# Eleven key and value units dealt from the third layer to the fourth, with the base products of the router ahead of them

**Profiler page.** How to read it: one execution, slowest core, us unless ns; L and a number is a source line. 1 busy time by engine, 2 the same in 40 slices (tenths; PEclk the granted TensorE clock), 3 DMA queues, 4 the chain that set the end, 5 groups by cost and what they waited for, 6 DMA issues and landing times. The chain is left out here.

```text
span 1893.0 us, 29094 instructions
## 1 busy us (share of the span) xinstructions
PE 1814.6 (96%) x10418; PEld 1531.7 (81%) x10418; DVE 1331.0 (70%) x2790; ACT 650.5 (34%) x1773; POOL 627.3 (33%) x423
## 2 busy tenths in 40 slices
PE   7999999999999999998998997889889999999998
PEld 6888889889988889886875663675778888888886
DVE  5666676666666676666537866687688888888886
ACT  3312222222212222124025755651343343334333
POOL 5523322233223332233141004363334333333331
PEclk9999999999999999999999997899999999999999
DMA  4101111111101111110010001200101110111011
GB/s 171 53 10 52 50 52 48 51 48 51 40 10 50 48 51 48 52 64 23 12 45 20 1 26 56 73 12 12 45 23 45 34 33 23 44 33 33 33 34 45
DMA packets 29879, 78.44 MB, mean 41 GB/s; under 512 B 3856, under 2 KB 10704, under 8 KB 29424
## 3 DMA queue, kind: packets, MB, share of 16 engines
q1 hardware_dynamic: 29808, 77.50, 12.2%
HBM read 75.39 MB, written 2.10 MB: 41 GB/s over the span
## 5 line engine op out<-in xcount | busy, mean ns | idle before, releaser
L637 POOL TENSOR_TENSOR l0x_comb<-l0x_neg,l0x_bias 128x1024 f32<-128x1024 f32 x32 | 76.5, 2390 | 427.6 <-DVE l0x_probs L1002 305.3
L900 ACT ACTIVATE l0x_probs_t<-bank 128x512 f32<-128x512 f32 x32 | 19.1, 597 | 540.6 <-PE bank L753 540.6
L2840 POOL TENSOR_TENSOR l3x_q<-l3x_q,l3x_cross 128x512 f32<-128x512 f32 x64 | 89.7, 1407 | 199.9 <-DVE l3x_q L1771 199.9
L36 PE MATMUL bank<-l0x_w_v_hi,ctx_hi 128*128 128x256 f32 x512 | 145.0, 283 | 0.0
L37 PE MATMUL bank<-l0x_w_v_lo,ctx_hi 128*128 128x256 f32 x512 | 144.9, 283 | 0.0
L38 PE MATMUL bank<-l0x_w_v_hi,ctx_lo 128*128 128x256 f32 x512 | 144.9, 283 | 0.0
L886 ACT ACTIVATE l0x_probs<-l0x_probs,l0x_top 128x129 f32<-128x129 f32 x256 | 99.4, 390 | 60.6 <-DVE l0x_top L1006 60.6
L3022 ACT ACTIVATE l3x_probs<-l3x_probs,l3x_top 128x128 f32<-128x128 f32 x256 | 99.1, 388 | 37.5 <-DVE l3x_top L3101 37.4
L629 POOL TENSOR_TENSOR l0x_w_qk_lo<-l0x_raw_qk,l0x_w_qk_hi 128x1024 fp32r<-128x1024 f32 x31 | 75.0, 2421 | 111.0 <-ACT l0x_w_qk_hi L893 111.0
L36 PE MATMUL bank<-l0x_qin_hi,l0x_w_qk_hi 128*128 128x512 f32 x256 | 106.1, 415 | 3.1 <-DVE l0x_qin_lo L1137 1.6
L36 PE MATMUL bank<-l3x_qin_hi,l3x_w_q_hi 128*128 128x512 f32 x256 | 106.0, 414 | 3.1 <-PEq L121 3.1
(11 more groups left out here) (465 smaller groups left out, 5262.5 us busy)
## 6 DMA issues: line engine op xcount, KB each, us to landing
l0x_raw_qk<-L_qk_dram SPq DMA_DIRECT2D x31, 512.0 KB, 5.1
l0x_raw_v<-L_v_dram SPq DMA_DIRECT2D x16, 512.0 KB, 5.1
l0x_raw_o<-L_o_dram SPq DMA_DIRECT2D x16, 512.0 KB, 5.7
l3x_raw<-L_q_dram SPq DMA_DIRECT2D x16, 512.0 KB, 3.5
l3x_raw<-L_o_dram SPq DMA_DIRECT2D x16, 512.0 KB, 3.4
kv_raw<-L_kv_dram SPq DMA_DIRECT2D x8, 512.0 KB, 3.5
l0x_ctx_raw<-ctx_t_dram SPq DMA_DIRECT2D x4, 512.0 KB, 6.2
x<-x_dram SPq DMA_DIRECT2D x8, 256.0 KB, 8.1
```

The source lines that it names most:

```text
L36: pe.matmul(out, lhs[0], rhs[0], start=start, stop=False)
L637: pool.tensor_tensor(comb[:, :, :], neg[:, :, :], bias[:, j:j + 1, :].to_broadcast([P, B, P]), ALU.add).then_inc(comb_ready, 1)
L900: act.activation(probs_t[:, 0:BH, :], bank[6][:, :].rearrange("p (b n) -> p b n", b=BH), ACT.Copy).then_inc(t_act, 1)
L2840: pool.tensor_tensor(dst[:, part], dst[:, part], cross[n][:, :], ALU.add).then_inc(rotated, 1)
```

**Starting point.**

| | us |
|---|---|
| median of 3 runs (lowest to highest) | 1893.92 (1893.58 to 1894.19) |
| profiled execution, its own time | 1894.75 |
| its span | 1893.0 |
| TensorE busy in the span | 1814.6 (96%) |
| VectorE busy | 1331.0 (70%) |
| ScalarE busy | 650.5 (34%) |
| GpSimd busy | 627.3 (33%) |
| one key unit, start to start in the timeline | 2.72 |
| one value unit, start to start | 1.44 |
| base product of one batch with its expert product, start to start | 4.29 |

**Task.**

```python
def _L2_xattn_ref(x, channel_map, conv_w, bn_gamma, bn_beta):   # "mix"
    ...
    crucial_features = crucial_channels * x                      # 0/1 mask from channel_map
    subcrucial_features = subcrucial_channels * x
    c_max = jnp.max(crucial_features, axis=1, keepdims=True)
    c_avg = jnp.mean(crucial_features, axis=1, keepdims=True) * (C / k)
    s_max = jnp.max(subcrucial_features, axis=1, keepdims=True)
    s_avg = jnp.mean(subcrucial_features, axis=1, keepdims=True) * (C / (C - k))
    ...                                                          # 7-tap conv, norm over batch, sigmoid
    return crucial_features * A_S1 + subcrucial_features * A_S2

def _L2_ffn_ref(x, W_base, b_base, W_router, lora_A, lora_B):    # "route"
    ...
    probs = jax.nn.softmax(xf @ W_router.T, axis=-1)
    topk_p, topk_i = jax.lax.top_k(probs, TOP_K)
    topk_p = topk_p / jnp.sum(topk_p, axis=-1, keepdims=True)
    w = jnp.sum(jax.nn.one_hot(topk_i, n_experts, dtype=xf.dtype) * topk_p[..., None], axis=1)
    h = jnp.einsum('td,erd->ter', xf, lora_A)
    lora_out = jnp.einsum('ter,eor,te->to', h, lora_B, w) * SCALING
    base = x @ W_base.T + b_base
    return base + lora_out.reshape(x.shape[:-1] + (W_base.shape[0],))

def _L3_xattn_ref(query, key, value, mask, wq, wk, wv, wo, curr_seq_pos):
    ...
    q = (query @ wq)...                                          # 32 heads of 128
    k = (key @ wk)...                                            # 8 groups; key = value = ctx_4096
    v = (value @ wv)...
    q = _apply_rope(q, curr_seq_pos)
    k = _apply_rope(k, curr_seq_pos)
    ...                                                          # softmax attention
    return out.transpose((0, 2, 1, 3)).reshape(bs, sq, N_Q_HEADS * D_V) @ wo
...
x = x + _L0_xattn_ref(_layernorm(x), ...); x = x + _L0_ffn_ref(_layernorm(x), ...)
x = x + _L1_xattn_ref(_layernorm(x), ...); x = x + _L1_ffn_ref(_layernorm(x), ...)
x = x + _L2_xattn_ref(_layernorm(x), ...); x = x + _L2_ffn_ref(_layernorm(x), ...)
x = x + _L3_xattn_ref(_layernorm(x), ctx_4096, ctx_4096, ...); x = x + _L3_ffn_ref(_layernorm(x), ...)

```

**Change tried.** It deals the same 48 units anew. Before the router's products, 11 units are made instead of 13; in the router 9 instead of 13, and now behind the first three base products instead of ahead of them; at the layer's end 3 instead of 8. The fourth layer's norm block makes 11 instead of 3, and 3 more stand between it and the first query projection. GpSimd's low half of item 5 moves from the end of the second layer behind the roots of the third. ScalarE's sums stand ahead of more of its drains, and one batch's sum goes to VectorE (`SUMS` 5 to 4). In the router the high half of item 8 and two drains no longer stand ahead of the exponential; item 10 is split in the fourth layer.

```diff
@@ -1837,7 +1837,7 @@
         pool.memset(self.ones[:, :], 1.0).then_inc(self.ones_done, 1)
         for b in range(B):
             self.norm.root(pool, b)
-        for i in range(6):
+        for i in range(5):
             self.ahead.low(pool, i)
 
 
@@ -2132,7 +2132,7 @@
 
     TAPS, PAD, KINDS, SETS = 7, 3, 4, 2
     LAG = 3
-    SUMS = 5
+    SUMS = 4
     E, R, TOP_K, SCALING = 8, 16, 2, 2.0
     TRIO = (range(0, 3), range(3, 6), range(6, 8))
 
@@ -2220,6 +2220,7 @@
             self.norm.root(pool, b)
             if b >= BH:
                 others(b - BH)
+        ahead.low(pool, 5)
         for b in range(BH, B):
             others(b)
         ahead.low(pool, 6)
@@ -2250,10 +2251,9 @@
         for b in range(B):
             pool.wait_ge(core.xn_done, B * self.norm2.n + b + 1)
             pool.tensor_tensor(core.x[:, b, :], core.x[:, b, :], self.bias[:, :], ALU.add).then_inc(self.biased, 1)
+        ahead.join(pool, 2)
         ahead.low(pool, 9)
-        ahead.join(pool, 4)
-        ahead.low(pool, 10)
-        ahead.join(pool, 7)
+        ahead.join(pool, 9)
 
 
     def turn(self, pe, b):
@@ -2292,7 +2292,7 @@
         core, bank, ahead, KINDS, SETS = self.core, self.core.bank, self.ahead, self.KINDS, self.SETS
         for b in range(1, B):
             self.turn(pe, b)
-            if b in (2, 4, 5):
+            if b in (2, 4):
                 ahead.multiply(pe, 1)
         ahead.multiply(pe, 5)
         pe.wait_ge(self.stat_done, 1)
@@ -2301,7 +2301,7 @@
             mm = pe.transpose(bank[0][0:KINDS * B, c * P:(c + 1) * P],
                               self.stat[:, c, :, :].rearrange("p k b -> p (k b)"), core.ident[:, :])
         mm.then_inc(self.stat_full, 1)
-        ahead.multiply(pe, 3)
+        ahead.multiply(pe, 2)
         pe.wait_ge(self.z_done, 1)
         product(pe, bank[1][0:SETS * B, :], [self.pick[:, :]], [self.acc[:, :]], True, True).then_inc(self.z_full, 1)
         pe.wait_ge(self.const_done, 2)
@@ -2329,10 +2329,10 @@
             self.turn_again(pe, b)
             self.logits(pe, b - 1)
         self.logits(pe, B - 1)
-        ahead.multiply(pe, 13)
         pe.wait_ge(self.base_loaded, 32)
         for b in range(3):
             self.base_product(pe, b)
+        ahead.multiply(pe, 9)
         for half in range(2):
             pe.wait_ge(self.h_done, half + 1)
             for y in range(BH):
@@ -2346,7 +2346,7 @@
                 self.base_product(pe, b)
             product(pe, bank[3 + b % 3][:, :], [self.ht[:, b * P:(b + 1) * P]], [self.w_b[:, :]], False, True
                     ).then_inc(self.o_full, 1)
-        ahead.multiply(pe, 8)
+        ahead.multiply(pe, 3)
 
 
     def fill(self, act, b):
@@ -2382,20 +2382,20 @@
             if b in (5, 6):
                 self.sums(act, 0, b - 5)
         self.fill(act, B - 1)
-        ahead.drain(act, 1)
-        for b in range(2, 5):
-            self.sums(act, 0, b)
-        ahead.drain(act, 1)
-        ahead.high(act, 6)
-        for b in range(5, B):
+        self.sums(act, 0, 2)
+        self.sums(act, 0, 3)
+        for b in range(BH, B):
             self.sums(act, 0, b)
             ahead.drain(act, 1)
+            if b == BH + 1:
+                ahead.high(act, 6)
         for b in range(self.SUMS):
             self.sums(act, 1, b)
             if b == 1:
                 ahead.drain(act, 1)
+        ahead.drain(act, 1)
         ahead.high(act, 7)
-        ahead.drain(act, 3)
+        ahead.drain(act, 1)
         act.wait_ge(self.tanh_in, 1)
         act.activation(self.z[:, :], self.z[:, :], ACT.Tanh, scale=0.5).then_inc(self.tanh_out, 1)
         ahead.drain(act, 1)
@@ -2411,20 +2411,18 @@
             if b >= 1:
                 self.fill_again(act, b - 1)
         self.fill_again(act, B - 1)
-        ahead.high(act, 8)
-        ahead.drain(act, 2)
         act.wait_ge(self.exp_in, 1)
         act.activation(self.p[:, :, :], self.p[:, :, :], ACT.Exp).then_inc(self.exp_out, 1)
         ahead.drain(act, 1)
+        ahead.high(act, 8)
+        ahead.drain(act, 5)
         ahead.high(act, 9)
-        ahead.drain(act, 8)
-        ahead.high(act, 10)
-        ahead.drain(act, 2)
+        ahead.drain(act, 3)
         for half in range(2):
             act.wait_ge(self.t_full, half + 1)
             act.activation(self.ht[:, half * HALF:(half + 1) * HALF], self.core.bank[half][:, :], ACT.Copy
                            ).then_inc(self.t_done, 1)
-        ahead.drain(act, 8)
+        ahead.drain(act, 3)
 
 
     def take_crucial(self, dve, b):
@@ -2730,12 +2728,16 @@
             sp.dma_start(raw_q[:, :, :, :], dram["L3_q"][0, :, :, :, :]).then_inc(raw_loaded, 16)
 
         def first_high(act):
-            ahead.drain(act, 3)
+            ahead.drain(act, 1)
+            ahead.high(act, 10)
             act.wait_ge(raw_loaded, 16)
             act.activation(w_q[0][0][:, :, :, :], raw_q[:, :, :, :], ACT.Copy).then_inc(raw_hi, 1)
+            ahead.drain(act, 8)
             ahead.high(act, 11)
+            ahead.drain(act, 2)
 
         def first_low(pool):
+            ahead.low(pool, 10)
             pool.wait_ge(raw_hi, 1)
             pool.tensor_tensor(w_q[0][1][:, :, :, :], raw_q[:, :, :, :], as_f32(w_q[0][0][:, :, :, :]), ALU.subtract
                                ).then_inc(raw_ready, 1)
@@ -2744,7 +2746,7 @@
         with ExitStack() as ctx1:
             xn = core.sb(ctx1, "l3x_xn", [P, B, D])
             norm_stage(core, xn, qin, first_loads, first_high, first_low, banks=6,
-                       pe_first=lambda pe: ahead.multiply(pe, 3))
+                       pe_first=lambda pe: ahead.multiply(pe, 11))
 
         ffn.norm.claim()
         v, cross = sb("v", [P, B, P]), [sb("cross0", [P, HALF]), sb("cross1", [P, HALF])]
@@ -3039,7 +3042,7 @@
                         act.activation(heads[j // 2][0][:, j % 2, half * HALF:(half + 1) * HALF], bank[6 + half][:, :],
                                        ACT.Copy).then_inc(h_hi, 1)
 
-                ahead.drain(act, 5)
+                ahead.drain(act, 8)
                 split_high(1, raw_q[:, :, :, :], w_q[1], 0)
 
                 def turn(g, first, last):
```

**Predicted.** TensorE was taken to set the end except in short waits, with the same 48 units kept. -7.6 us before the router, +5 in it and +6.8 behind it gave +4.2 us, 1898 us, between 1889.5 and 1903.

**Effect.** The edit cost 0.64% of the run time.

| | before | after |
|---|---|---|
| median, us | 1893.92 (5 runs) | 1908.6 (5 runs) |
| lowest to highest, us | 1892.11 to 1894.22 | 1903.07 to 1909.37 |
| ratio, 95% interval | | 1.0064 [1.0053, 1.0075] |
| span of the profiled execution, us | 1893.0 | 1907.6 |
| mean granted clock of TensorE in it | 0.985 | 0.981 |

The kernel is slower by 14.7 us in the medians and by 14.6 us in the two spans. The five runs after lie in two groups, 1903.07 and 1903.81 us at a mean granted clock of 0.984, and 1908.6 to 1909.37 us at 0.980 to 0.981; the profiled one is of the second group, so its difference is at the upper end.

A forecast was written before the change was run, and what follows sets the result against it.

The forecast's parts named there:

- the stall in the router: Router: late GpSimd joins idle TensorE about 6.5 us, plus 2 us at lower clock, less 3.2 us of units; +5 us.
- the gain ahead of it: Mixing ahead of the router: item 5's low half, the sums and one key unit leave the path; together -7.6 us.
- the loss behind it: Between last output and first projection: 17 units instead of 11, 8.6 us less about 1.8 us for freer ScalarE; +6.8 us.
- The first term: Third layer's start: without item 5's low half holding back the roots, the mixing starts about 3.7 us earlier.
- The other two: Mixing: TensorE's wait for ScalarE's sums shrinks about 1.4 us; one key unit behind it goes, about 2.5 us counting.
- The way to the other side: Router: joins in time or VectorE's lateness hidden, TensorE not stalling; -7.6 - 3.2 + 6.8 = -4.0 us, 1889.9 us.

**Why the prediction was wrong in size and right in direction.**

The prediction said slower, 1898 us with an upper end of 1903; measured were 1908.6 us. Its mechanism, TensorE stopped in the router because GpSimd's joins come late, is the main cause. Three terms of its sum were off, and all to the same side: the stall in the router by 5.0 us, the gain ahead of it by 3.6 us and the loss behind it by 0.9 us. The stages below are read from TensorE's rows of the profiled executions: the stretch from the second layer's last pair of table products to the router's last logits (89.1 us before, 85.1 after), the router from there to its last output product (58.3 and 68.3), and from there to the first scores of the fourth layer (42.4 and 50.1).

**The main cause.** VectorE's rotation of the third key unit waits for GpSimd's first join. In the changed kernel GpSimd reaches it only behind item 8's low half and eight bias additions; item 8's high half needs the twelfth unit; and since only eleven are made before the router now, the twelfth stands behind three base products. TensorE waited 10.09 us for VectorE's first addition. With four joins put ahead of item 8 and nothing else changed, the time fell from 1908.6 to 1893.87 us; with the base products put behind the units and the joins left, to 1894.24 us. The wait is gone in both, and the router takes 55.1 us instead of 68.3. So either end of the chain undone takes away all of the loss, and either half alone is harmless: eleven units made ahead with the base products behind the units is the 1894.24 us, and the new router orders on the kernel before, where thirteen units are made ahead, took 1894.34 us.

**The stall was under-sized.** The prediction forecast 6.5 us of waiting and 2 us at the lower clock, less 3.2 us of units that are gone (5.3 us, for which it put 5). It had the first join nearly right: some 28.5 us behind the router's start by its times, 27.2 us measured (1257.16 to 1284.39). It put the first addition 11 us behind that join; it came 15.8 us behind (1300.22), as VectorE's four rotations stood between them and each ran beside work of GpSimd. The timeline of VectorE and GpSimd in the changed kernel:

```profile
1286.90 2.80 POOL L1696 TENSOR_TENSOR kv_w_lo<-kv_raw,kv_w_hi 128x1024 fp32r<-128x1024 f32 x1
...
1287.50 2.75 DVE L1767 TENSOR_TENSOR kv_cross<-kv_keys,kv_rope 64x512 f32<-64x512 f32 x1
...
1294.11 0.69 DVE L1766 TENSOR_TENSOR kv_cross<-kv_keys,kv_rope 64x512 f32<-64x512 f32 x1
...
1294.16 1.76 POOL L1752 TENSOR_TENSOR kv_keys<-kv_keys,kv_cross 128x512 f32<-128x512 f32 x1 [1.35 <-DVE kv_keys L1771]
...
1294.81 1.66 DVE L1767 TENSOR_TENSOR kv_cross<-kv_keys,kv_rope 64x512 f32<-64x512 f32 x1
...
1300.22 0.68 DVE L2581 TENSOR_TENSOR x<-x,bank 128x512 f32<-128x512 f32 x1
```

The rows at 1294.11 and 1294.81 are the same operation on the two halves of the rows, 0.69 and 1.66 us, with a join on GpSimd from 1294.16 on. With no GpSimd instruction beside it (at 1304.99) the second takes 0.69 us too. The first rotation ran beside a join and item 9's low half and took 5.2 us, the next three 3.1 us each, where one alone takes 2.1 us (1304.29 to 1306.40). The Trainium skill says in "SBUF — State Buffer", under "Who interferes with whom", that a VectorE instruction with two inputs in SBUF contends with a GpSimd instruction that reads SBUF; this trace agrees, with 0.97 us more for the second half beside each of the next three joins, though the first half ran at 0.69 us beside the start of the same join. So TensorE waited 10.1 us and not 6.5. The slow rotations alone do no harm: with the base products behind the units they took as long, and TensorE did not wait. Behind the wait it ran slower; two stretches of the changed kernel and one of the kernel before, where 1.00 under PEclk is 2.4 GHz and 0.50 would be 1.2 GHz throughout:

```profile
core 0: us, PE busy (x) PEld busy (x) DVE busy (x) ACT busy (x) POOL busy (x), PEclk, DMA share, GB/s
1301.00:1308.00 7.00, 6.95 (x10) 3.05 (x11) 5.26 (x8) 0.00 (x0) 1.92 (x2) 0.58 0.00 1
1308.00:1326.00 18.00, 18.00 (x47) 8.19 (x46) 14.13 (x21) 0.00 (x0) 4.80 (x4) 1.00 0.00 0
```

```profile
1297.30:1319.00 21.70, 21.70 (x53) 9.66 (x52) 18.37 (x28) 0.00 (x0) 5.69 (x5) 1.00 0.00 1
```

The clock was 0.58 right behind the wait, where the kernel before had 1.00 through its output products. The base product of the fourth batch took 6.4 us instead of 3.4; the prediction had 2 us for this. Together the router took 10.0 us more where 5 were forecast.

**The gain before the router was over-sized.** Forecast were -7.6 us, three terms; measured were -4.0. The first term, 3.7 us for item 5's low half, was right: moved alone on the kernel before, it shortened the stretch up to the router by 3.8 us and brought 1890.02 us. The other two, 1.4 us for the sums and 2.5 us for a key unit, gave 0.2 together in the execution profiled, and at most 2.3 in any with the same instructions. TensorE's wait for the sums did shrink, from 4.37 to 3.21 us, but only because TensorE came to it later. Counted from the second layer's last pair of table products, the transposes of the sums began at 37.0 us, and at 36.7 us where item 5's low half was moved alone. ScalarE's drains between the sums now waited for TensorE:

```profile
1197.82 0.60 ACT L1725 ACTIVATE kv_keys<-bank 128x512 f32<-128x512 f32 x1 [0.95 <-PE bank L38]
...
1203.26 0.60 ACT L1725 ACTIVATE kv_keys<-bank 128x512 f32<-128x512 f32 x1 [0.96 <-PE bank L38]
```

and TensorE's five units, which these drains copy out, took 15.5 instead of 13.9 us, behind a wait of 2.2 us. The unit taken out behind the sums uncovered VectorE's convolution, for which TensorE now waited, and the clock was lower behind it:

```profile
PE bank L35 <- DVE l2x_pick L2488: 2.9, 1, 2.9
```

```profile
1218.00:1229.00 11.00, 8.27 (x23) 4.84 (x24) 4.39 (x14) 1.17 (x2) 0.54 (x1) 0.53 0.11 41
```

```profile
1223.30:1232.00 8.70, 6.07 (x20) 3.74 (x20) 4.16 (x12) 1.23 (x2) 0.54 (x1) 0.80 0.00 1
```

The wait and the first row of the clock are the changed kernel, the second the same part of the kernel before: 0.53 of the full clock against 0.80. Not all of that is shown to come from the wait. With item 5's low half moved alone TensorE did not wait for the convolution, and the unit behind still took 5.5 us, as in the changed kernel, against 4.6 before; the clock there was 0.66. The two key units had filled waits: put back, with the joins ahead of item 8, they made the stretch from ScalarE's high half of item 5 to the router no longer, 82.9 us against 83.5 without them (and 85.7 in the changed kernel).

**The end of the layer was nearly right.** Forecast were +6.8 us for six more units between the router's last output and the first projection; the stretch took 7.7 us more. Where the 0.9 us come from is open. In the changed kernel a unit waited 2.01 us for ScalarE, which stood behind the weight load. But with the base products behind the units that wait was 0.54 us and the stretch as long, 50.1 us, as the units around it ran at a granted clock of 0.74 instead of 1.00. Six value units of 1.44 us, 8.6 us, came to stand behind the last output. For them the router became 3.2 us shorter (58.3 to 55.1 us in the two runs without the stall), and the mixing, where the other 5.4 us were taken out, only by 0.2 to 2.3 us. Two key units dealt back to the mixing, and two value units fewer in the norm block, took the time to 1888.35 us, 5.5 us under the same kernel without it (1893.87, with four joins ahead of item 8), about their full length of 2 x 2.72 us.

**The way to the other side** that the prediction named, 1889.9 us if TensorE did not stall in the router, was 4 us too low: without the stall the kernel took 1893.87 us, as the gain before the router was 3.6 us smaller and the loss behind it 0.9 us larger than forecast.

**What to carry to other kernels.**

Where background work is dealt anew, follow each in-order queue from the item that waits for the moved unit: here one unit behind three products held a weight split, that held the additions and joins behind it on GpSimd, those VectorE, and VectorE TensorE. A unit is free only where the engine waits anyway; take the waits of the stretch that it leaves and of the stretch that it goes to, and count it in full where there is no wait. A change made of several moves is worth timing in parts: one of them, a low half put behind the roots, was faster by 0.24% and hidden in a change slower by 0.64%.

**What was not expected of the hardware.**

- The router's VectorE chain ran much faster once GpSimd's bias additions were out of its way: the first comparison of the probabilities, 512 elements, took 1.68 us beside them in the kernel before and 0.69 us in the changed one, and the chain from the last logits to its last product took 8.0 us instead of 19.4, of which 4.0 were a wait for the exponential behind ScalarE's drains. None of it showed in the time, as VectorE then waited 20.5 us for the join. The timeline, before and after:

```profile
1268.00 1.68 DVE L2558 TENSOR_TENSOR l2f_wide<-l2f_p 128x512 f32<-128x512 f32 x1
```

```profile
1259.13 0.69 DVE L2556 TENSOR_TENSOR l2f_wide<-l2f_p 128x512 f32<-128x512 f32 x1
```

- The same instructions ran at either clock in different executions. Behind the same wait of 3.21 us for the sums, two units ran at a granted clock of 1.00 in the changed kernel and at 0.68 in the execution with four joins put ahead of item 8. The product behind them began 45.9 and 45.8 us into the stretch, in the first behind an idle wait of 2.88 us for VectorE's convolution, in the second right behind the slower units. The clock up to the next transposes was 0.50 in the first and 0.80 in the second, and the router began 2.1 us later in the first, counted from the same point.
- In the changed kernel the part behind that wait gave back 1.7 of the 2.0 us that the unit taken out had gained: counted from the second layer's last table products, the convolution's product came 5.9 us earlier than before, but the transposes of its result only 4.2 us.
